# Moving the next batch's row statistics and normalisation to earlier heads in a fused adaLN block

### What is the reference?

```python
h = _layernorm(x, axis=-1) * (1 + ca) + sa
x = x + ga * attention(h)          # 16 heads, causal, softmax over 512 keys
h = _layernorm(x, axis=-1) * (1 + cb) + sb
x = x + gb * ffn(h)                # base matrix and the best 2 of 8 LoRA experts
```

### What does the change do?

Statistics of token tiles 0 and 1 move from the last group's first head into the third group's third head (`group(n)` with `score(3, ...)`), those of tiles 2 and 3 with the variances into its fourth head, where `score(0, ...)` belongs to the last group's first head. The normalising pass `rows_normed` moves up to the place where statistics of tiles 0 and 1 stood. GpSimd's `rstd_of` moves from the last group's first head to a place before `normalise(0, 3)` in the third group. The first seven batches are concerned.

```diff
                     score(1, 1)
                     reciprocal(1, 0)
                     if more:
-                        dve.wait_ge(x_in, x_loads)
-                        row_stats(0)
-                        row_stats(1)
+                        rows_normed()
                     reciprocal(1, 1)
                     turn(2)
                     score(1, 2)
                     turn(3)
                     reciprocal(1, 2)
                     score(1, 3)
-                    if more:
-                        row_stats(2)
-                        row_vars(row_stats(3))
                     reciprocal(1, 3)
                     query(h0 + 2)
                     if more:
                         project(0, n % NG == 1)
-                        rows_normed()
                         project(1, n % NG == 1)
...
                 if not first and not last:
                     project(1, n % NG == 1)
+                if x_loads and not last:
+                    dve.wait_ge(x_in, x_loads)
+                    row_stats(0)
+                    row_stats(1)
                 if not last:
                     query(h0 + 4)
...
                     reciprocal(0, 1)
                     score(0, 2)
+                    if x_loads:
+                        row_stats(2)
                     score(0, 3)
+                    if x_loads:
+                        row_vars(row_stats(3))
                     reciprocal(0, 2)
                     reciprocal(0, 3)
...
-                    group(n0 + g, False, False, more)
+                    group(n0 + g, False, False, more, pl.at("batch") * 32 + 32 if more and g == NG - 2 else 0)
...
                 normalise(1, 2)
-                if last and more:
-                    rstd_of(0, NT)
-                    pl.done("normed")
...
-                    for i in range(NT):
-                        normalise(0, i)
+                    normalise(0, 0)
+                    normalise(0, 1)
+                    normalise(0, 2)
+                    if more and (n + 1) % NG == NG - 1:
+                        rstd_of(0, NT)
+                        pl.done("normed")
+                    normalise(0, 3)
```

More of the change, by code:

```diff
@@ L1655, in batch @@
                 nc.vector.tensor_copy(modb[:, 2 * NC:4 * NC], modT[:, 2 * NC:4 * NC, b]).then_inc(mod_b, 1)
-                group(n0 + NG - 1, False, True, more, pl.at("batch") * 32 + 32)
+                group(n0 + NG - 1, False, True, more)
                 if more:
```

### What did one profiled run look like?

One profiled execution on the slowest core, in us unless ns is written; L12 is line 12 of the kernel. 1 busy time (PEld: TensorE's weight loads), 2 busy tenths in 40 slices (PEclk: granted clock), 3 DMA queues, 4 the chain that ended last, 5 costly groups with the idle time before them and its releaser, 6 DMA issues.

```text
span 2117.0 us, 31372 instructions
## 1 busy us (share of the span) xinstructions
PE 2021.3 (95%) x10860; PEld 1689.6 (80%) x10860; DVE 1401.5 (66%) x4061; ACT 852.3 (40%) x2155; POOL 826.0 (39%) x905
## 2 busy tenths in 40 slices
PE   6889999999999999999999999999999999999987
PEld 2448888888878888788878888788888888788876
DVE  4456666676676666776676767766667766766654
ACT  2324434354433444254333544244442544334431
POOL 2124434354244442444344442454424542444422
PEclk9999999999999999999999999999999999999997
DMA  8977553555554653565535655546535655447541
GB/s 322 376 243 180 153 145 128 172 147 156 173 169 111 182 157 107 163 173 159 156 123 157 152 156 161 175 117 182 152 126 157 167 145 169 129 140 169 147 148 57
DMA packets 111668, 344.06 MB, mean 163 GB/s; under 512 B 13954, under 2 KB 14114, under 8 KB 109464
## 3 DMA queue, kind: packets, MB, share of 16 engines
q1 hardware_dynamic: 108360, 330.95, 54.1%
q0 software_dynamic: 3152, 11.10, 1.3%
HBM read 211.90 MB, written 29.43 MB: 114 GB/s over the span
## 4 chain that ended last, share of the span: by engine, by line
PE 78%; DVE 10%; ACT 5%; DMA 4%; POOL 1%; issue 1%; SPq 1%; POOLq 0%; DVEq 0%; ACTq 0%
PE mb L314 16%; PE mb L312 16%; PE mb L313 16%; PE mb L418 5%; PE sk L312 5%; PE sk L314 5%; PE sk L313 5%; PE sk L407 3%; PE sk L406 3%; DMA kk<-rr 2%; DMA acc<-in_wmod 1%; ACT pr L936 1%; DVE pT L1260 1%; PE mb L484 1%; DVE sk L1243 1%
## 5 line engine op out<-in xcount | busy, mean ns | idle before, releaser
L1738 POOL TENSOR_TENSOR pr<-pr,rsm 128x128 f32<-128x128 f32 (+3 forms) x512 | 369.0, 721 | 876.4 <-DVE rsm L1254 870.4
L936 ACT ACTIVATE pr<-sk,nb 128x128 f32<-128x128 f32 (+3 forms) x512 | 270.9, 529 | 437.0 <-DVE nb L1246 435.8
L1260 DVE TENSOR_TENSOR pT<-mb,pT 128x128 fp32r<-128x128 f32 (+3 forms) x512 | 236.8, 484 | 68.5 <-ACT pT L943 65.8
L1243 DVE CUSTOM_DVE_ANT_0 sk<-sk,cst 128x128 f32<-128x128 f32 (+3 forms) x512 | 249.2, 487 | 2.2 <-PE sk L407 2.2
L943 ACT ACTIVATE pT<-mb 128x128 fp32r<-128x128 f32 (+3 forms) x512 | 203.5, 437 | 98.9 <-PE mb L418 90.4
L418 PE MATMUL mb<-cst,pr 128*128 128x128 f32 x1280 | 205.9, 276 | 12.0 <-DVE qa L1189 7.8
L312 PE MATMUL sk<-kvT,qa 128*128 128x128 f32 (+3 forms) x512 | 190.8, 373 | 17.3 <-DVE qa L1189 7.3
L1189 DVE SCALAR_TENSOR_TENSOR qa<-mb,qbias,qa 128x512 fp32r<-128x512 f32 x128 | 95.2, 747 | 139.8 <-ACT qa L898 139.8
L418 PEld LDWEIGHTS mb<-cst,pr 128*128 128x128 f32 x1280 | 150.4, 141 | 31.2 <-DVE qa L1189 11.9
L312 PE MATMUL mb<-pT,kvr 128*128 128x512 f32 (+3 forms) x512 | 160.3, 313 | 15.6 <-DVE pT L1260 15.6
L1733 POOL TENSOR_TENSOR rr<-rr 128x512 fp32r<-128x512 f32 x124 | 160.8, 1319 | 26.7 <-ACT rr L931 26.7
(11 more groups left out here) (215 smaller groups left out, 4902.7 us busy)
## 6 DMA issues: line engine op xcount, KB each, us to landing
kk<-rr SPq DMA_DIRECT2D x256, 256.0 KB, 4.7
wvo<-wvo_d SPq DMA_DIRECT2D x32, 2048.0 KB, 8.0
wp<-wp_d SPq DMA_DIRECT2D x129, 384.0 KB, 4.6
q<-rr SPq DMA_DIRECT2D x256, 128.0 KB, 3.8
wr<-wr_d SPq DMA_DIRECT2D x33, 768.0 KB, 5.8
xn<-in_x SPq DMA_DIRECT2D x16, 1024.0 KB, 9.3
pT<-base_d SPq DMA_DIRECT2D x8, 2048.0 KB, 8.0
rr<-in_heads_w SPq DMA_DIRECT2D x16, 576.5 KB, 7.2
```

The costliest lines, as they stand in the source:

```text
L936: nc.scalar.activation(pr[:, j % 2, o:o + w], sk[i][:, 0:w], ACT.Exp, bias=nb[:, j % 2, i:i + 1], scale=-1.0, accum_out=sm[:, j % 2, i:i + ...
L1243: nc.vector.tensor_tensor_reduce(ps, ps, maskt[:, S - w:S], -SCALE, 3.0e38, ALU.add, ALU.min, nmx[:, j % 2, i:i + 1]).then_inc(s_min, 1)
L1260: nc.vector.tensor_tensor(pTv[:, LO, at[0], at[1]], mb[pl.slot("m")][:, 0:w].rearrange("p (k n) -> p k n", n=P), pTv[:, HI, at[0], at[1]], ...
L1738: nc.gpsimd.tensor_tensor(pr[:, j % 2, o:o + w], pr[:, j % 2, o:o + w], rsm[:, j % 2, i:i + 1].broadcast_to([P, w]), ALU.mult).then_inc(p_ ...
```

### How fast was the old version?

| | before |
|---|---|
| time, median of 3 runs | 2115.23 us (2114.06 to 2117.36) |
| profiled execution, its own time | 2118.84 us |
| span of the profile | 2117.0 us |
| PE busy | 2021.3 us (95%) |
| DVE busy | 1401.5 us (66%) |
| ACT busy | 852.3 us (40%) |
| POOL busy | 826.0 us (39%) |
| chain that ended last | PE 78%, DVE 10%, ACT 5%, DMA 4% |

### What happened to the run time?

Change in run time: +0.69%.

| | before | after |
|---|---|---|
| time, median | 2116.30 us (4 runs, 2114.06 to 2117.93) | 2131.94 us (4 runs, 2127.11 to 2132.66) |
| ratio to before | | 1.0069, 95% interval 1.0054 to 1.0084 |
| profiled execution, its own time | 2118.84 us | 2127.11 us |
| span of the profile | 2117.0 us | 2125.3 us |

The change makes the kernel slower by 0.54% to 0.84%, which is 11.4 to 17.8 us of 2116.3. The ratio is the middle of its interval; the quotient of the medians is 1.0074. Nothing was added to the work: both programs have 31372 instructions, and the busy times of the page after are those of before to within 3 us.

What follows compares the result with a forecast made beforehand. TensorE was taken to bound the kernel where the change acts; waits of about 1.0 and 0.9 us lose 1.9 us per batch, seven times, 13.3 us, giving 2128.5 us, range 2121 to 2132.

Steps and rivals of the forecast that it cites:

- No gain: From 276 to 319 us TensorE is busy 43.00 of 43.00 us, so VectorE work taken out there releases nothing.
- The strongest way to a faster kernel: At 319 to 332 us TensorE's 0.89 us idle vanishes, slack swallows the delay: 6 us saved, 2109 us; chance faster 0.06.
- A first wait: Third group's last head: 1.87 us of statistics ahead of rows 2's reciprocal, 0.9 us slack; TensorE's turn waits about 1.0 us.
- A second wait: Third group's last head: GpSimd's 1.04 us power ahead of normalising rows 3; TensorE, already 1.0 late, waits another 0.9 us.
- Statistics of tiles 0 and 1: Moved into the third group's third head, these fall into idle VectorE time; no wait was counted for them.
- The normalising passes at the top of the last group: They delay VectorE, but TensorE next has a query and four projections, long enough for VectorE to catch up.
- The sum of 1.9 us a batch: Both waits at the third group's turns together, lost seven times, 13.3 us; TensorE has no idle time just after to absorb it.

### Why was the prediction right?

The main cause of the slowdown is VectorE's statistics of token tiles 2 and 3, placed in the last head of a batch's third group ahead of the reciprocal that GpSimd's normalisation of rows 2 waits for. TensorE has nothing else in its list ahead of the turn (transpose) of these rows, so it stands idle until they are normalised. With these statistics alone moved into idle places of VectorE, the kernel took 2115.28 us, ratio 1.0001 to the kernel before, against 1.0069 for the change.

- No gain was forecast, because TensorE was busy without a break where the work was taken out (43.00 of 43.00 us). That held: nothing became faster there, and the idle time of the stretch behind it stayed at 0.88 us (0.89 before). The strongest way to a faster kernel was that this wait would vanish because tokens are normalised sooner. It did not: by the profile TensorE waits there for VectorE's eviction of a query, 0.9 us before and after, and not for the tokens.
- A first wait of about 1.0 us was forecast at the turn of rows 2, from 1.9 us of work ahead of the reciprocal less 0.9 us to spare. The turn came 1.23 us after the last score matmul in place of 0.12: 1.11 us. The forecast left out that some 0.14 us pass between the end of the normalisation (293.80) and the turn (293.94), so there was less to spare than 0.9 us.
- A second wait of 0.9 us was forecast at the turn of rows 3, from GpSimd's power. It came 0.95 us after the score in place of 0.17: 0.78 us. That is some 0.1 us less than forecast where the first wait was some 0.1 us more, so the two misses cancel in the sum, which is luck. With the power alone behind that normalisation, this wait vanished and the kernel took 2123.93 us.
- The two costs do not add up as separate ones. By the distance from batch to batch the statistics alone cost 1.31 us, the power alone 0.13 us, both together 1.96 us. With both moved away it is 0.15 us, so the 0.13 us are no cost that can be told from nothing: the power by itself is hidden, and stands bare once the statistics have taken the time to spare.
- Statistics of tiles 0 and 1 were said to fall into idle time of VectorE. The kernel after shows it in VectorE's timeline, where the idle time ahead of the query's eviction shrank from 1.82 us to 0.62 us and the eviction still waited for ScalarE. Before:
```profile
283.93 0.75 DVE L1189 SCALAR_TENSOR_TENSOR qa<-mb,qbias,qa 128x512 fp32r<-128x512 f32 x1 [1.82 <-ACT qa L898]
```
and after
```profile
274.61 1.28 DVE L1287 BATCH_NORM_STATS2 stats<-xn 128x6 f32<-128x512 f32 x2
276.51 0.75 DVE L1189 SCALAR_TENSOR_TENSOR qa<-mb,qbias,qa 128x512 fp32r<-128x512 f32 x1 [0.62 <-ACT qa L898]
```
- The normalising passes at the top of the last group were said to be harmless, because TensorE next has a query and four projections. Moving them back changed nothing that shows: 2130.81 us, and a median of 247.52 us per batch as with the change.
- The sum of 1.9 us a batch, 13.3 us in all, was measured as 1.96 us a batch and 13.4 to 14.0 us from the first batch's last group to the eighth's, by where the distance is taken. The time itself, 2131.94 us, lies 3.4 us above the forecast of 2128.5 and only 0.06 us inside the range, which ends at 2132. The difference of the medians is 15.6 us with an interval of 11.4 to 17.8 us, which holds 13.3 and 14.0; what makes up the rest of the 15.6 us was not found.

The Trainium skill, Perfetto Trace Analysis, section Optimization Strategy, advises to take the gaps of the most contended engine and find the semaphore that ends each. The traces agree: by total busy time nothing had changed here to within 3 us, and TensorE's gaps ahead of the turns (line 418) with GpSimd as their releaser, 17 of 13.2 us after and 3 of 2.3 us before, gave the cause.

### What carries over to other kernels?

Where an engine is busy without a break, moving another engine's work out from beside it gained nothing here; look instead at what the work is put in front of. In an in-order queue the entries behind can pay for it: 1.87 us of statistics moved the reciprocal behind them from 1.84 us ahead of TensorE's score matmul to 0.03 us after its start. So compare the length of what is inserted with the time to spare of the next entry that the bottleneck engine waits for, and follow it over all engines of the chain: a small operation that was hidden on the second engine may stand bare once the first has used up the time to spare. Places where the queue showed idle time ahead of its next entry took the same statistics at no cost that can be told from noise (2115.28 us against 2115.34 before).

### What was not expected of the hardware?

The stage up to the first batch's last group differs from one profile to the next by half the effect measured. The first copy into `modb`, at the head of that group, starts at 300.32 us in the profile before and at 293.49 us in the profile after. So the two spans differ by 8.3 us only, while the seven batches after that copy differ by 13.4 us (1732.38 less 1719.01), and what follows the last copy by 1.8 us. Distances between equal instructions of successive batches settle what two single spans do not.

A single batch varies too, so the median of these distances is used. With the normalising passes put back the first distance was 249.24 us in place of 247.5. There TensorE idled 1.23 us up to 373.52, waiting for an eviction, and from 374.40 to 377.40 its granted clock was 0.50, the lower of its two levels, before it rose to 1.00 again. With the change alone it idled 1.07 us at the same place, and the granted clock stayed at 1.00 up to 378.

The four normalising passes took 2.57 us before, 1.98 us after and 1.91 us with the passes put back, the same four instructions. In the kernel before GpSimd began a normalisation at 310.39, just ahead of the passes at 310.52; in the kernel after GpSimd's 128x128 normalisation that fell into the passes took 0.63 us in place of 0.40. The Trainium skill, SBUF — State Buffer, section Who interferes with whom, says that VectorE, in some forms of instruction, and GpSimd share one pair of ports, that whoever comes first holds it for its whole instruction and that the other waits. The traces fit that, and the first copy into `modb` shows more of it. It took 0.22 us before, 0.33 us with the change, and 1.05 to 1.08 us in all seven batches with the statistics alone moved away, where GpSimd was normalising rows 3:
```profile
297.42 1.08 DVE L1656 COPY modb<-modT 128x8 f32<-128x8 f32 x1
297.44 1.03 POOL L1740 TENSOR_TENSOR pr<-pr,rsm 128x512 f32<-128x512 f32 x1
```
In the first batch of each of the three kernels the copy ended 0.02 or 0.03 us after a normalisation on GpSimd. Which of the two came first is not told by their starts, 0.02 us apart, and no run here changed this overlap by itself, so the cause is argued and not shown. The kernel with the longest copies took 2115.28 us, as long as the kernel before.
